# Stacks of a gated cross-attention kernel read by single loads, with the first sequence projected ahead of the mask branch

### What is the reference?

```python
x = x + tanh(g_xattn) * attention(layernorm(x), ctx)       # 8 sequences of 256 tokens, width 512
#   q = x Wq.T + bq (32 heads of 16), k, v = ctx W.T + b (8 groups), scores / 4,
#   scores masked by mask_SxS2 (256 x 256) and by pad_mask (8 x 256), softmax, out @ Wo.T + bo
x = x + tanh(g_ffn) * ffn(layernorm(x))                    # 8 experts (top 2 of a sigmoid gate) + a shared one
```

### What was edited?

The high part of a query and of a key is stored twice, so that one load fills the 48 rows of a stack; the padding row lies in `k_d` as row 48. The first sequence's projections stand ahead of the branch, the mask count's product among them. Projections Q1 to V1 move to later units, and the reciprocal, its store and its load to earlier ones. Raw weights go through the memory of `w13`: Wo and the shared weights are fetched in body 0, and the experts' `w13` in bodies 1 and 7. GpSimd fills the stacks' constant rows chunk by chunk.

```diff
-PREP = [(11, "T0"), (12, "T1"), (13, "K"), (14, "Q0"), (16, "Q1"), (18, "Q2"), (20, "Q3"), (21, "V0"), (22, "V1")]
+PREP = [(11, "T0"), (12, "T1"), (13, "K"), (14, "Q0"), (17, "Q1"), (20, "Q2"), (22, "Q3"), (25, "V0"), (26, "V1")]
...
-        q_d = dram("q_d", (B, CH, P, 2, L))
-        k_d = dram("k_d", (B, P, 2, L))
-        pad_d = dram("pad_d", (B, L))
...
+        q_d = dram("q_d", (B, CH, P, 3, L))
+        k_d = dram("k_d", (B, G, HD + 1, 3, L))
...
-        raws = [[WqT], [s2T, gateT, s1T, s3T], [WoT]]
-        N_W = [1, 5, 6]
-        SPLIT_AT = {1: (1, 0), 2: (1, 1), 3: (1, 2), 5: (1, 3), 12: (2, 0)}
+                [(Wo, raw(DC * D, 2048))],
+                [(S2, raw(HC * D, 4096)), (Gt, raw(DC * E, 7168)), (S1, raw(DC * HID, 5120)), (S3, raw(DC * HID, 6144))]]
+        raws = [[WqT], [WoT], [s2T, gateT, s1T, s3T]]
+        N_W = [1, 2, 6]
+        SPLIT_AT = {(0, 26): (1, 0), (1, 2): (2, 0), (1, 3): (2, 1), (1, 4): (2, 2), (1, 6): (2, 3)}
...
             load_weights(0)
+            sp.dma_start(Wk[:, :], WkT).then_inc(s_wkv, 16)
             sp.dma_start(c_raw[:, :, :], ctxT[0]).then_inc(s_c, 16)
-            sp.dma_start(Wk[:, :], WkT).then_inc(s_wkv, 16)
             sp.dma_start(Wv[:, :], WvT).then_inc(s_wkv, 16)
-            sp.wait_ge(s_cprep, 3)
-            sp.dma_start(pad_d, f(pad_f[:, :])).then_inc(s_padw, 16)
-            load_weights(1)
+            consts = [(bv_b[:, :], bv.partition_broadcast(P)),
+                      (gates[:, 0:1], g_xattn.partition_broadcast(P)), (gates[:, 1:2], g_ffn.partition_broadcast(P)),
+                      (tgbo[:, :], bo.partition_broadcast(P)), (eb_b[:, :], expert_bias.partition_broadcast(P))]
+            for dst, src in consts:
+                sp.dma_start(dst, src).then_inc(s_const, 16)
+            sp.wait_ge(s_cprep, 1)
+            sp.dma_start(k_d[:, :, HD, 0], f(pad_f[:, :]).unsqueeze(1).broadcast_to([B, G, L])).then_inc(s_padw, 16)
...
-                sp.dma_start(k_d[nb], f(k_sg[:, :, :])).then_inc(s_kw, 16)
+                kv = k_d[nb, :, 0:HD].rearrange("s d w q -> s d (w q)")
+                sp.dma_start(kv[:, :, 0:L], f(k_sg[:, hi, :])).then_inc(s_kw, 16)
+                sp.dma_start(kv[:, :, L:3 * L], f(k_sg[:, :, :])).then_inc(s_kw, 16)
...
-                sp.dma_start(q_d[nb, c], f(q_sg[:, c % 2])).then_inc(s_qw[c % 2], 16)
+                sp.dma_start(q_d[nb, c, :, 0:2], f(q_sg[:, c % 2])).then_inc(s_qw[c % 2], 16)
+                sp.dma_start(q_d[nb, c, :, 2], f(q_sg[:, c % 2, hi])).then_inc(s_qw[c % 2], 16)
...
-                qv = q_d[nb, c].rearrange("(s d) w q -> w d s q", d=HD)
-                kv = k_d[nb, 32 * c:32 * c + 32].rearrange("(s d) w q -> w d s q", d=HD)
-                for row, w in ((0, hi), (HD, lo), (2 * HD, hi)):
-                    sp.dma_start(f(qs[row:row + HD]), qv[w]).then_inc(s_stk[c], 16)
-                for row, w in ((0, hi), (HD, hi), (2 * HD, lo)):
-                    sp.dma_start(f(ks[row:row + HD]), kv[w]).then_inc(s_stk[c], 16)
-                sp.dma_start(f(ks[ROW_PAD:ROW_PAD + 1]), pad_d[bass.ds(nb, 1)].unsqueeze(1).broadcast_to([1, 2, L]))\
+                ready((s_p2, nb * UNITS - UNITS + 8 * c + 8), (s_qw[c % 2], nb * 64 + 32 * (c // 2) + 32),
+                      (s_kw, nb * 32 + 32))
+                sp.dma_start(f(qst[0:ROW_PAD, c]), q_d[nb, c].rearrange("(s d) w q -> (d w) s q", d=HD))\
+                  .then_inc(s_stk[c], 16)
+                sp.dma_start(f(kst[0:ROW_PAD + 1, c]),
+                             k_d[nb, 2 * c:2 * c + 2].rearrange("s d w q -> (d w) s q")[0:ROW_PAD + 1])\
                   .then_inc(s_stk[c], 16)
...
                 store_k(nb, idx)
-                for c in range(CH):
-                    store_q(nb, c, idx)
-                for c in range(2):
-                    if c == 0:
-                        ready((s_prep, 2))
-                        ready((s_padw, 16))
-                    load_stack(nb, c)
+                store_q(nb, 0, idx)
+                store_q(nb, 1, idx)
+                ready((s_padw, 16))
+                ready((s_rows, 4))
+                load_stack(nb, 0)
+                store_q(nb, 2, idx)
+                ready((s_rows, 8))
+                load_stack(nb, 1)
+                store_q(nb, 3, idx)
+                ready((s_rows, 16))
             def body(b, attn, nxt, prev, old, base, par0):
...
+                    if isinstance(b, int) and b == 0 and u in (7, 16):
+                        load_weights({7: 1, 16: 2}[u])
...
                     if u == 14 and attn:
                         load_stack(b, 3)
-                    if prev and u in (5, 20):
-                        load_values(b - 1, u // 20)
-                    if prev and u in (5, 21):
-                        store_r(b - 1, u // 21)
-                    if prev and u in (9, 23):
-                        load_r(b - 1, u // 23)
+                    if prev and u in (5, 19):
+                        load_values(b - 1, u // 19)
+                    if prev and u in (5, 19):
+                        store_r(b - 1, u // 19)
+                    if prev and u in (9, 21):
+                        load_r(b - 1, u // 21)
                     if u == 17 and attn:
                         max_row(b, 1, idx)
-                    if nxt and u in (15, 17, 19, 21):
-                        store_q(b + 1, (u - 15) // 2, idx)
+                    if nxt and u in (15, 18, 21, 23):
...
+            def rows(c):
+                tiles = ((qst[64:STACK, c], 0.0), (kst[64:STACK, c], 1.0), (qst[0:64, c], 1.0), (kst[0:64, c], 0.0))
+                for k, (tile, value) in enumerate(tiles):
+                    if c or k:
+                        pool.wait_ge(s_rows, 4 * c + k)
+                    pool.memset(tile.bitcast(F32), value).then_inc(s_rows, 1)
             def ready(*waits):
...
+                if prev:
+                    normalise(b - 1, 1)
+                    low_values(b - 1, 1)
                 if nxt:
                     values(b + 1, 0, idx)
                 if prev:
-                    normalise(b - 1, 1)
-                    low_values(b - 1, 1)
                     deviation2(b - 1, 0)
                     deviation2(b - 1, 1)
                 if nxt:
                     values(b + 1, 1, None)
+                if isinstance(b, int) and b == 1:
+                    pool.wait_ge(s_wlo, N_W[2])
+                    for e in range(E // 2):
+                        pool.dma_start(w13[:, e], w13T[e]).then_inc(s_w13, 16)
+                if isinstance(b, int) and b == B - 1:
+                    for e in range(E // 2, E):
+                        pool.dma_start(w13[:, e], w13T[e]).then_inc(s_w13, 16)
...
             def prepare(nb, idx, par):
+                pool.wait_ge(s_prep, 2)
+                rows(0)
+                pool.wait_ge(s_rows, 4)
                 deviation1(nb)
-                pool.wait_ge(s_rs1, 1)
-                pool.memset(qst[64:STACK].bitcast(F32), 0.0)
-                pool.memset(kst[64:STACK].bitcast(F32), 1.0).then_inc(s_rows, 1)
-                pool.wait_ge(s_rows, 1)
-                pool.memset(qst[0:64].bitcast(F32), 1.0)
-                pool.memset(kst[0:64].bitcast(F32), 0.0).then_inc(s_prep, 1)
-                pool.wait_ge(s_prep, 2)
+                pool.wait_ge(s_xn1, NT)
+                rows(1)
+                pool.wait_ge(s_rows, 8)
                 pool.memset(v_st[:, :, :, :], 0.0).then_inc(s_prep, 1)
                 pool.wait_ge(s_prep, 3)
                 pool.memset(v_st[:, :, :, HD:HD + 1], 1.0).then_inc(s_prep, 1)
+                pool.wait_ge(s_prep, 4)
+                rows(2)
+                rows(3)
+                pool.wait_ge(s_rows, 16)
                 for e in range(E):
                     pool.memset(down[:, :, e:e + 1], float(E - e)).then_inc(s_prep, 1)
-                for e in range(E):
-                    pool.dma_start(w13[:, e], w13T[e]).then_inc(s_w13, 16)
                 values(nb, 0, idx)
                 values(nb, 1, None)
...
-            act.activation(gates[:, :], gates[:, :], ACT.Tanh).then_inc(s_gate, 1)
             def high_weight(lot, k):
                 act.wait_ge(s_wraw[lot], 16 * len(lots[lot]))
                 w, src = lots[lot][k]
                 act.activation(w[hi][:, :], src, ACT.Copy).then_inc(s_whi, 1)
-            for k in range(N_W[0]):
...
             def prepare(nb, idx, par):
+                high_weight(0, 0)
                 for _, name in PREP:
+                    if name == "K":
+                        act.wait_ge(s_const, 16 * N_CONST)
                     item(name, nb, idx[name], idx[name] % 2, idx)
+                act.activation(gates[:, :], gates[:, :], ACT.Tanh).then_inc(s_gate, 1)
             def body(b, attn, nxt, prev, old, base, par0):
...
             for t in range(NT):
                 stats1(0, t)
-            dve.wait_ge(s_const, 16 * N_CONST)
             dve.memset(ones_b[:, :], 1.0).then_inc(s_same, 1)
```

(134 more changed lines are left out.)

3 lines of the change are left out of this document (removed).

### Where does the old version spend its time?

The page is one execution under the profiler, slowest core; times in us unless marked ns, Lnnn a source line. Parts: engine busy times, 40 slices in busy tenths (PEclk is TensorE's granted clock), DMA queues, the critical chain, the costliest instruction groups (busy, mean ns, idle before and its releaser), DMA issues. The chain is left out here.

```text
span 836.8 us, 15086 instructions
## 1 busy us (share of the span) xinstructions
PE 695.0 (83%) x4417; PEld 481.2 (58%) x4417; DVE 452.3 (54%) x1017; ACT 290.4 (35%) x601; POOL 109.3 (13%) x132
## 2 busy tenths in 40 slices
PE   0345999899699799969979979989447999999998
PEld 0344757577477577758757758557236444444443
DVE  4517674467467556745736746634223455555554
ACT  1020454344344443433524434434210333333332
POOL 7400002102101210210210210110230000000000
PEclk9965978899899988988988989859667999999999
DMA  4785565455444643733644533421326012222211
GB/s 152 162 241 111 111 139 139 92 122 139 104 113 117 146 104 83 162 75 91 173 85 113 138 101 80 103 57 42 102 63 127 22 46 61 63 63 63 63 44 44
DMA packets 67696, 84.85 MB, mean 101 GB/s; under 512 B 15624, under 2 KB 44112, under 8 KB 67408
## 3 DMA queue, kind: packets, MB, share of 16 engines
q1 hardware_dynamic: 63504, 77.58, 36.4%
q0 software_dynamic: 2304, 6.29, 4.0%
q10 hardware_dynamic: 1856, 0.57, 0.3%
HBM read 60.48 MB, written 29.70 MB: 108 GB/s over the span
## 5 line engine op out<-in xcount | busy, mean ns | idle before, releaser
L623 ACT ACTIVATE probs<-ps 128x512 f32<-128x512 f32 x256 | 146.5, 598 | 153.1 <-PE ps L957 152.8
L831 DVE TENSOR_REDUCE mx<-ps 128x2 f32<-128x512 f32 x256 | 171.5, 683 | 47.2 <-PE ps L938 46.8
L1106 PE MATMUL ps_h<-w,q_sg 128*128 128x512 bf16 x512 | 132.9, 383 | 5.2 <-PEq L77 5.2
L938 PE MATMUL ps<-kst,qst 65*128 65x256 f32 x512 | 125.6, 331 | 12.9 <-DVE mx L831 7.7
L938 PEld LDWEIGHTS ps<-kst,qst 65*128 65x128 f32 x512 | 95.8, 211 | 61.9 <-issue 24.6
L957 PE MATMUL ps<-qst,kst 66*128 66x512 f32 x256 | 114.8, 450 | 5.2 <-DMA qst<-mrow 3.9
L1157 DVE SCALAR_TENSOR_TENSOR hid<-ps_h,sc_in,up 128x256 bf16<-128x256 f32 x128 | 61.9, 483 | 87.3 <-ACT up L1147 86.3
L1147 ACT ACTIVATE up<-ps_h,sc_in 128x256 f32<-128x256 f32 x128 | 60.7, 475 | 120.2 <-PE ps_h L1106 119.6
L1106 PEld LDWEIGHTS ps_h<-w,q_sg 128*128 128x128 bf16 x512 | 49.9, 99 | 67.8 <-issue 10.6
L970 PE MATMUL psa<-probs,v_st 128*32 128x256 f32 x1024 | 78.9, 432 | 1.2 <-ACT probs L623 1.2
L1124 PE MATMUL ps_o<-probs,hidT 128*128 128x512 bf16 x256 | 76.2, 380 | 0.8 <-DVE hidT L1163 0.8
(11 more groups left out here) (126 smaller groups left out, 1132.2 us busy)
## 6 DMA issues: line engine op xcount, KB each, us to landing
qst<-q_d SPq DMA_DIRECT2D x96, 128.0 KB
q_d<-q_sg SPq DMA_DIRECT2D x32, 256.0 KB, 2.2
a_d<-a_sb SPq DMA_DIRECT2D x32, 256.0 KB, 2.2
x_n<-in_x SPq DMA_DIRECT2D x8, 512.0 KB, 4.3
c_raw<-in_ctxT SPq DMA_DIRECT2D x8, 512.0 KB, 3.3
w<-in_w13T POOLq DMA_DIRECT2D x8, 512.0 KB, 16.0
a_dn<-a_d SPq DMA_DIRECT2D x16, 256.0 KB
a_lo<-r_d SPq DMA_DIRECT2D x16, 256.0 KB
```

The costliest lines, as they stand in the source:

```text
L623: act.activation(probs[:, v % 8, :], ps2[v % 2][:, :, :].rearrange("p h q -> p (h q)"), ACT.Exp, scale=HD ** -0.5).then_inc(s_exp, 1)
L831: dve.tensor_reduce(mx[:, c % 2, 0:8 * NT].rearrange("p (h t) -> p h t", t=NT)[:, h:h + 2, w // 2], ps1[u % 2][:, :, :], AX_X, ALU.max)\
L938: last = pe.matmul(o[:, i, :], qst[0:ROW_MAX, c, h, t * P:t * P + P], kst[0:ROW_MAX, c, g % 2, :], start=(i == 0 or not masked), stop=not ...
L1106: last = pe.matmul(o, xb[:, t, c, :], w13[:, e, c, :], start=(c == 0), stop=(c == DC - 1))
```

### How fast was the old version?

| | before |
|---|---|
| median of three runs | 839.02 us (834.45 to 839.38) |
| profiled execution: its time, its span | 838.73 us, 836.8 us |
| PE busy | 695.0 us (83%) |
| DVE busy | 452.3 us (54%) |
| ACT busy | 290.4 us (35%) |
| mean granted clock | 0.884 |
| first and last pass 1 product start | 67.28 us, 568.1 us |

### Did it help?

The kernel now needs 5.3% less time.

| | before | after |
|---|---|---|
| median | 839.20 us (834.45 to 840.18, 4 runs) | 794.31 us (790.62 to 796.48, 4 runs) |
| ratio to before, 95% interval | | 0.947 (0.942 to 0.952) |
| profiled execution: its time, its span | 838.73 us, 836.8 us | 796.48 us, 794.1 us |
| first score product starts | 67.28 us | 40.75 us |
| body 0 | 42.7 us | 47.1 us |

A body is counted from the first maximum that VectorE takes in it to the first of the next (L831 before, L863 after). The span falls by 42.7 us: 26.5 at the start, 2.6 in body 1 and 18.1 in bodies 2 to 6 are gained, 4.4 is lost in body 0. The drained body (the one behind body 7, which has the last output product and no scores of its own) and the expert phase hardly move.

What follows compares the result with a forecast made beforehand. The prediction took TensorE to bound the kernel, busy 695.0 of 836.8 us. It summed 27 (start) + 24 (loop) + 1 (drained body) + 2 (VectorE's weight work) = 54 us gained, so 785 us, 8 in 10 between 766 and 807.

Steps and rivals of the forecast that it cites:

- the start: Before the first score product: transposes begin at about 11 us, not 33.40, and scores at 39 to 41; about 27 us gained.
- The drained body: Behind body 7: with no stack load in front, its 17.2 us wait for a_lo gains little, perhaps 1 us.
- That stall, ahead of the fourth query projection: At the start: a 10.87 us wait until staging is written out, beside the expert weights' fetch; the forecast start omits it.
- The second term: In the loop: reciprocals read earlier, ahead of the stack loads, make a_lo some 4 us earlier per body, 24 us in all.
- the six waits that were counted: The output product's waits for a_lo outside the drained body: 30.2 us in all, expected to shrink by 6 x 4 us.
- the added staging stores cost nothing on TensorE: Storing high parts twice adds staging stores; these were claimed to cost TensorE nothing.
- The 2 us for VectorE's weight work: Splitting weights in body 1 takes VectorE's work out of the narrow first units: 2 us gained.

### Why the prediction held, and which of its steps failed

The main cause of the measured gain is the start. TensorE begins the first score product at 40.75 us in place of 67.28, 26.5 of the 42.7 us by which the span fell; bodies 2 to 6, the loop, give 18.1, and body 0 takes 4.4 back (a body is the stretch in which one sequence's scores are made). The prediction had summed the start as 11 us until x and the masks are there, 23 us of projections without their stall, and 7 us for reading the count and entering the branch, 27 us gained in all. The number held, in part by luck, since the errors of its parts cancelled: the transposes began at 13.24 us, the projections took 21.5 us with a stall still in them, and count and branch left TensorE idle for 6.0 us. That stall, ahead of the fourth query projection, was taken to go away and only halved, from 10.87 to 5.66 us.

Moving the experts' weight fetch alone, in the kernel before, started the scores 14.7 us earlier and took the time from 838.2 to 826.5 us in one run: with that fetch in flight the keys' staging store (their way to DRAM, from where they are read back as stacks) had held ScalarE up by 12.17 us, and without the fetch that wait was gone. The prediction named the fetch beside the stall and priced it at 10.87. What keeps 5.66 us of the stall in the changed kernel is open. The doubled stores are not it, since with single stores it was still 5.16 us; the padding row's store now goes out right ahead of the keys' (at 21.81 and 22.74 us), and no run takes that apart. The remaining 11.8 us of the start are what the fetch leaves by subtraction; that they come from the projections, which no longer wait for the branch and for the constants, is argued and not shown by a run. Part of that wait was VectorE's: before, it read the mask count at 26.07 us, though the count's product had ended at 15.11, because a mask product that took 7.22 us and the norm stood ahead of the reading; after, it was read at 20.63.

The second term was the loop: a_lo, the operand of the output product, some 4 us earlier in six bodies, 24 us. It was mis-sized. Measured from the first maximum that VectorE takes in a body, a_lo is written 1.6 us earlier (its writing starts at 53.5 us in place of 55.1, means of five bodies), and bodies 2 to 6 give 18.1 us together, 3.6 each; of the six waits that were counted, the one in body 7 had been 0.7 us and held nothing to gain. Body 1 has such a wait too, which the profile lists under "issue": 4.0 us before and 2.0 after, most of the 2.6 us that this body gains. The load of the reciprocals is issued 2.4 us earlier, but takes 4.4 us in place of 3.9 until GpSimd starts on it, and the reciprocals themselves come 1.0 us later in the body, though they stand one unit (of a body's 32) earlier in the order. The rest of the gain is behind the output product, where TensorE, which no longer idles for 5.9 us ahead of it, runs on without a stretch at half clock: from the output product's start to the next body took 11.3 us before and 9.3 after. Such a stretch now stands behind the wait for the exponentials instead, and TensorE's busy time in a loop body has hardly fallen (59.8 us before and 59.4 after, means of five bodies).

Putting only the units of the reciprocals back in the changed kernel cost 23.9 us (818.2), so without the early units there is no gain in the loop. They don't carry it alone: the same units in the kernel before gave only 13.4 us (824.8). There the reciprocals' load took 6.3 us to arrive, with seven stack loads behind it, but the reciprocals came 2.0 us earlier than in the changed kernel, a_lo was written as early in the body (from 53.4 us on), and the output product started as early (54.7 us). What was missing is behind that: TensorE, which had idled 4.2 to 4.7 us ahead of the product, took 11.4 us from its start to the next body, in place of 9.3. In the changed kernel the idle time stands some 15 us earlier, at the exponentials; which other part of the change brings that about, no run takes apart.

One step of the prediction failed outright: that the added staging stores cost nothing on TensorE. The keys' doubled stores land some 7 us after the first goes out, and ScalarE waits for them before it can write the second query into the buffer that they share: 3.9 to 4.8 us in each of bodies 2 to 6, where it had been 2.6 to 3.0. TensorE's wait for the exponentials rose from 1.1 to 23.5 us. The 2 us for VectorE's weight work, moved out of body 0, failed too: the body lost 4.4 us. It has 3.0 us of the wait for the exponentials, and its granted clock fell from 0.78 to 0.75; but with single stores that wait was 1.0 us and the body still took 47.3, so the cause of the loss stays open. The drained body (the last output product, with no scores beside it) was forecast to gain 1 us and gained none; its wait for a_lo was 17.2 us before and 18.4 after.

It would be wrong to say that the doubled stores cost 23.5 us. With the keys in a buffer of their own the wait moved to the first query's store and the kernel took 791.3 us, where the changed kernel took 794.3. With single stores and five loads a stack the wait for the exponentials fell to 7.6 us, the wait for a_lo outside the drained body rose from 1.7 to 12.9 us, and the kernel took 800.1 us. In all three the output product starts 54.8 to 55.0 us into a loop body, whichever wait stands ahead of it: removing one wait brings up another. Which transfers to shorten so that all of them give way stays open. With only an eighth of the residual loaded from the second sequence on, 448 KB less in each body and another result computed, the kernel took 784.6 us, but with those waits almost as long as before (20.5 us for the exponentials): 2.6 of the 3.0 us that body 4 was shorter stood in TensorE's busy time, at a granted clock of 0.94 in place of 0.89.

### What carries over to other kernels?

Look for a bulk fetch in flight while the first staging round trips run: moving it was, taken alone, more than half of the gain at the start. When a chain of small transfers sets the pace, look at what is issued right behind its load, and not only at where the load stands: the reciprocals' load took 6.3 us with seven stack loads behind it, 5.6 with five and 4.4 with two. And price a wait that is taken away against the next one in the same body: three waits of 2 to 5 us (for the exponentials, for the maxima and for a_lo) took each other's place here, and of two edits that removed or shortened one of them, one left the time where it was (791.3 us beside 794.3) and the other gained nothing either (800.1).

### What did the hardware show unexpectedly?

A short wait of TensorE costs more than itself. The windows of one body of the changed kernel show it around a wait of 3.5 us for the exponentials (each line: start and end us, length, busy us of PE, PEld, DVE, ACT and POOL, granted clock, DMA share, GB/s): while TensorE idles, the granted clock falls from full to half (1.2 of 2.4 GHz), and it is still at half at 253 us, with TensorE fully busy again.

```profile
247.00:248.00 1.00, 0.00 (x0) 0.00 (x0) 0.00 (x0) 0.00 (x0) 0.56 (x1) 1.00 0.79 242
249.00:250.00 1.00, 0.00 (x0) 0.00 (x0) 0.26 (x1) 0.77 (x2) 0.00 (x0) 0.50 0.92 263
253.00:254.00 1.00, 1.00 (x5) 1.00 (x6) 0.87 (x2) 0.00 (x0) 0.00 (x0) 0.50 0.20 71
255.00:256.00 1.00, 1.00 (x9) 0.96 (x9) 0.00 (x0) 0.11 (x1) 0.00 (x0) 0.94 0.47 129
```

In the changed kernel and in the one that loads an eighth of the residual, bodies 3 to 6 took 61.3 to 62.0 us where this wait was 2.7 to 3.2 us, and 64.3 to 64.5 us where it was 3.4 to 4.0. The difference of some 2.5 us isn't the wait's alone. A loop body has another stretch at half clock some 14 us in, ahead of this wait, and that one too is longer in the longer bodies: over 14 us around it the granted clock was 0.76 in body 4 of the changed kernel and 0.88 in body 5, and the wait began 35.6 and 34.3 us into these bodies. What lengthens the first stretch no run shows.

```profile
286.00:300.00 14.00, 13.89 (x83) 10.48 (x85) 8.84 (x22) 5.08 (x12) 0.94 (x2) 0.76 0.22 43
350.20:364.20 14.00, 13.60 (x97) 10.09 (x96) 9.95 (x25) 5.83 (x13) 0.94 (x2) 0.88 0.27 55
```

Body 2, beside which half of the experts' weights come in, doesn't follow this: with an eighth of the residual it took 64.5 us at a wait of 2.4 us.

VectorE can be held up by a memset on GpSimd. In the timelines before the change one mask product took 7.22 us, as long as the memset beside it; after the change, with no memset but only copies of some 0.4 us beside it, the same operation took 0.46 us, and the norm behind it no longer had to wait until 23.31.

```profile
16.17 7.22 DVE L698 TENSOR_SCALAR mnegT<-x 128x512 bf16<-128x512 uint8 x1
23.31 2.84 DVE L686 TENSOR_SCALAR x_n<-x_n,mv,rs 128x512 f32<-128x512 f32 x2
...
16.02 7.09 POOL L545 MEMSET qst<- 64x8192 f32 x1
```

The Trainium skill (SBUF — State Buffer, section "Who interferes with whom") says that GpSimd and VectorE's operations in modes that use two ports (tensor_scalar, which this one is, can enter them when its operands allow it) take a shared pair of ports for a whole instruction, and that the one that comes second is blocked until the first is through. The trace agrees: the memset starts at 16.02 us and VectorE's operation at 16.17, and that operation ends at 23.39, just behind the memset's end at 23.11.
